# Attention with row maxima over pairs of banks, half of the causal masking on TensorE, and no loop

**Trace summary.** The page is one execution under the profiler, slowest core; times in us unless marked ns, Lnnn a source line. Parts: engine busy times, 40 slices in busy tenths (PEclk is TensorE's granted clock), DMA queues, the critical chain, the costliest instruction groups (busy, mean ns, idle before and its releaser), DMA issues. The chain is left out here.

```text
span 822.4 us, 16432 instructions
## 1 busy us (share of the span) xinstructions
PE 686.4 (83%) x4276; PEld 319.9 (39%) x4324; DVE 541.7 (66%) x1718; ACT 460.9 (56%) x1002; POOL 224.0 (27%) x329
## 2 busy tenths in 40 slices
PE   0844397999999979999989999999987889968992
PEld 0522021333333323333333333333323766746672
DVE  3998396888888858888868888888500758210111
ACT  1454003777777747767757767767875554323440
POOL 8557000121122111121121221221222001760553
PEclk9976555999999989999999999999998859998996
DMA  6234522010110110210210101200081501443430
GB/s 112 80 140 139 174 86 83 19 55 26 65 57 27 62 63 14 71 38 36 72 45 32 67 24 55 69 5 2 3 210 45 114 1 40 141 136 124 141 108 16
DMA packets 65321, 57.47 MB, mean 70 GB/s; under 512 B 31569, under 2 KB 58962, under 8 KB 62928
## 3 DMA queue, kind: packets, MB, share of 16 engines
q1 hardware_dynamic: 54080, 48.08, 19.0%
q0 software_dynamic: 2560, 6.03, 2.0%
q10 hardware_dynamic: 8592, 2.30, 1.3%
HBM read 34.65 MB, written 21.64 MB: 68 GB/s over the span
## 5 line engine op out<-in xcount | busy, mean ns | idle before, releaser
L818 ACT ACTIVATE probs<-psum 128x512 f32<-128x512 f32 (+3 forms) x768 | 323.5, 498 | 147.7 <-PE psum L728 118.9
L707 PE MATMUL psum<-KS,QS 72*128 72x512 bf16 (+3 forms) x768 | 245.2, 350 | 45.3 <-PEq L293 20.2
L872 DVE CUSTOM_DVE_ANT_0 psum<-psum,causal 128x128 f32<-128x128 f32 (+3 forms) x512 | 246.1, 503 | 39.4 <-PE psum L707 38.2
L728 PE MATMUL psum<-QS,KS 128*128 128x512 bf16 (+3 forms) x720 | 217.8, 330 | 6.4 <-ACT probs L818 5.4
L876 DVE TENSOR_REDUCE firstmax<-psum 128x1 f32<-128x512 f32 x256 | 175.9, 687 | 52.4 <-PE psum L707 51.9
L743 PE MATMUL psum<-probs,VS 128*32 128x512 f32 (+3 forms) x1536 | 166.7, 506 | 8.3 <-issue 7.5
L685 POOL TENSOR_SCALAR_AFFINE_SELECT probs<-probs 128x512 f32<-128x512 f32 x128 | 81.4, 636 | 319.8 <-ACT probs L818 319.8
L728 PEld LDWEIGHTS psum<-QS,KS 128*128 128x128 bf16 x768 | 73.1, 97 | 190.4 <-ACT probs L818 135.9
L707 PEld LDWEIGHTS psum<-KS,QS 72*128 72x128 bf16 x768 | 74.6, 99 | 130.3 <-DVE rowmax L872 42.9
L872 DVE DVE_READ_ACCUMULATOR2_ANT rowmax<- 128x1 f32 x512 | 71.7, 140 | 0.6
L1236 POOL DMA_INDIRECT sorted_rows<-rowbuf,slot x32 | 31.5, 985 | 69.4 <-DVE slot L1427 59.9
(11 more groups left out here) (160 smaller groups left out, 613.3 us busy)
## 6 DMA issues: line engine op xcount, KB each, us to landing
QS<-q_parts SPq DMA_DIRECT2D x48, 192.0 KB
KS<-k_parts SPq DMA_DIRECT2D x48, 192.0 KB
sorted_rows<-empty SPq DMA_DIRECT2D x1, 4112.0 KB, 17.8
w_s<-in_L_ffn_w_dram SPq DMA_DIRECT2D x16, 256.0 KB, 4.6
VS<-v_columns SPq DMA_DIRECT2D x16, 236.0 KB
q_parts<-parts SPq DMA_DIRECT2D x8, 384.0 KB, 2.6
k_parts<-parts SPq DMA_DIRECT2D x8, 384.0 KB, 3.3
v_columns<-vwin SPq DMA_DIRECT2D x8, 334.0 KB, 3.7
```

The lines of the kernel that those rows point to most:

```text
L707: pe.matmul(rows[buf][:, 0:w], QS[0:STACK, g, h, qt * P:(qt + 1) * P], KS[0:STACK, g, h, c * 512:c * 512 + w], start=True, stop=True).then ...
L728: pe.matmul(cols[c % COLS][:, 0:n], KS[:, g, h, kt * P:(kt + 1) * P], QS[:, g, h, q0:q0 + n], start=True, stop=True).then_inc(s_cols, 1)
L818: act.activation(probs[:, r % 4, h, 0:n], cols[(r * HG + h) % COLS][:, 0:n], ACT.Exp).then_inc(s_exp, 1)
L872: dve.tensor_tensor_reduce(tile, tile, causal[:, 512 - n:], 1.0, MASKED, ALU.add, ALU.max, rowmax[:, w, qt, h:h + 1]).then_inc(s_max, 1)
```

**Timings so far.**

| what | before |
|---|---|
| median of 3 runs | 824.39 us |
| profiled execution, span | 822.4 us |
| PE busy | 686.4 us (83%) |
| VectorE (DVE) busy | 541.7 us (66%) |
| ScalarE (ACT) busy | 460.9 us (56%) |
| GpSimd (POOL) busy | 224.0 us (27%) |
| L818 exponentials | 323.5 us |
| L872 masked row maxima | 246.1 us |
| L876 plain row maxima | 175.9 us |

**Task.**

```
x = L0_attn_x                                   # 4 x 1024 x 128 f32
y = layernorm(layernorm(x), ln_w, ln_b)         # 16 heads of 8
q, k, v = y @ wq, y @ wk, y @ wv                # per head
scores = q @ k.T / sqrt(8) + causal             # 1024 x 1024 per head, 64 heads in all
attn = softmax(scores) @ v
x = x + layernorm(x) + attn @ wo
x = x + mixture_of_experts(layernorm(x))        # 8 experts, capacity, shared fallback; not touched
```

**Change tried.** Row scores go into pairs of banks (two heads each, 4 banks in two pairs), and VectorE takes one reduction over both heads. For query tiles 1, 3, 5 and 7 the causal term is put into the bank by a matmul of the identity with a bf16 triangle, ahead of the scores; the others keep the masked maximum on VectorE, one head at a time. The candidates are joined, negated, in one reduction. The negated maxima of all eight tiles are turned in one 96-row transpose instead of eight of 12 rows, and the output transposes share the ring of pairs. One output bank is left instead of two. All 16 groups are written out without a loop, and 37 row units of pairs (of 24 per group) run in the opening, instead of 84 single ones (of 48 per group).

```
-LEAD = 3
-SHARES = (2, 1, 0, 1)
-TURN_LAG = 9
-ROWS = 3
+LEAD = 13
+BEFORE_TURN = 2
+MASKED_BY_PE = (1, 3)
...
+def row_units(tiles):
+
+    wide = [(qt, False, hs) for qt in range(tiles // 2, tiles) for hs in range(2)]
+    last = [(qt, True, hs) for hs in range(2) for qt in sorted(range(tiles), key=lambda t: -(t % 4))]
+    out = []
+    while wide or last:
+        out += last[:1] + wide[:1] + last[1:2]
+        wide, last = wide[1:], last[2:]
     return out
+
+def unit_width(unit):
+
+    return (unit[0] % 4 + 1) * P if unit[1] else 512
+
+def unit_cost(unit):
+
+    return 2 * unit_width(unit) + (400 if unit[1] and unit[0] % 4 not in MASKED_BY_PE else 150)
...
+    ring = rows(0, 0, NU) + rows(1, 0, BEFORE_TURN) + [("turn", 0)] + rows(1, BEFORE_TURN, LEAD)
...
+        work = rows(i + 1, LEAD, NU) + rows(i + 2, 0, BEFORE_TURN)
+        work += [("turn", i + 1)] * (i + 1 < groups) + rows(i + 2, BEFORE_TURN, LEAD)
...
+                if i > 0 and (k, h) == (1, 2):
+                    ring.append(("out", i - 1, 1))
+                    done += out_cost
+                if (k, h) == (ends[0] + 2, 0):
+                    ring.append(("out", i, 0))
+                    done += out_cost
...
-        rows = [psum[:, i] for i in range(ROWS)]
-        cols = [psum[:, ROWS + i] for i in range(COLS)]
-        outs = [psum[:, 6], psum[:, 7]]
+        cols = [psum[:, 4 + i] for i in range(COLS)]
+        outs = psum[:, 7]
...
+                def row_piece(buf, j, u):
+
+                    g = j % G
+                    qt, last, hs = units[u]
+                    n = unit_width(units[u])
+                    k0 = (qt + 1) * P - n if last else 0
+                    for x in range(2):
+                        h, bank = 2 * hs + x, psum[:, 2 * buf + x]
+                        seeded = last and qt % 4 in MASKED_BY_PE
+                        if seeded:
+                            pe.matmul(bank[:, n - P:n], identb[:], triangle[:], start=True, stop=False, skip_group_check=True)
+                        piece = pe.matmul(bank[:, 0:n], QS[0:STACK, g, h, qt * P:(qt + 1) * P],
+                                          KS[0:STACK, g, h, k0:k0 + n], start=not seeded, stop=True, skip_group_check=True)
+                    piece.then_inc(s_rows, 1)
+
+                def turn_maxima(buf, j):
+                    pe.wait_ge(s_negm, j + 1)
+                    pe.transpose(psum[0:MROWS, 2 * buf].bitcast(BF16)[:, 0:P], negm[:, j % 2].rearrange("p c h t -> p (c h t)"),
+                                 identb[:]).then_inc(s_mturn, 1)
...
+                def fill(n):
+
+                    x = ring[n]
+                    if n >= 2:
+                        before = ring[n - 2]
+                        if before[0] == "row":
+                            pe.wait_ge(s_max, before[1] * NU + before[2] + 1)
+                        elif before[0] == "turn":
+                            pe.wait_ge(s_mrow, before[1] + 1)
+                        else:
+                            pe.wait_ge(s_norm, 2 * before[1] + before[2] + 1)
...
+                def values(i, k):
+                    g, R = i % G, i * NR + k
+                    qh, kt, q0, n = rounds[k]
+                    if kt == 0 and 2 * i + qh > 0:
+
+                        pe.wait_ge(s_oevac, 2 * i + qh)
...
-                step(0, 0, G, None)
-                with pe.Fori(0, B - 1) as b:
-                    for g in range(G):
-                        step(*plus(b, g + 1), G, (b, g))
+                for i in range(GROUPS):
+                    for k in range(NR):
+                        values(i, k)
+                        j, r = divmod(i * NR + k + AHEAD, NR)
+                        for h in range(HG):
+                            if j < GROUPS:
+                                col(j, r, h)
+                            for n in slots[i, k, h]:
+                                fill(n)
...
+                            if h == 1 and k in ends:
+                                evac(i, ends.index(k))
...
+                    c = cand[:, j % 2, qt, 2 * hs:2 * hs + 2, 0 if last else 1]
+                    pair = psum[:, 2 * buf:2 * buf + 2, 0:n]
+                    if last and qt % 4 not in MASKED_BY_PE:
+                        wait_apart(dve, s_rows, j * NU + u + 1, s_passed_dve)
+                        for x in range(2):
+                            ins = dve.tensor_tensor_reduce(pair[:, x], pair[:, x], causal[:, 512 - n:], 1.0, MASKED, ALU.add, ALU.max,
+                                                           c[:, x:x + 1])
+                        ins.then_inc(s_max, 1)
+                    else:
+                        dve.wait_ge(s_rows, j * NU + u + 1)
+                        dve.reduce_max(c, pair, AX.X).then_inc(s_max, 1)
+
+                def join(j):
+
+                    dve.wait_ge(s_max, (j + 1) * NU)
+                    dve.tensor_reduce(negmax[:, j % 2].rearrange("p h t -> p t h"), cand[:, j % 2], AX.X, ALU.max,
+                                      negate=True).then_inc(s_whole, 1)
...
+                for n, x in enumerate(ring):
+                    if x[0] == "row":
+                        maxima(n % 2, *x[1:])
+                        if x[2] == 0 and x[1] > 0:
+                            join(x[1] - 1)
```

More of the change, by code:

```diff
@@ L42, in attention_plan @@
             rounds.append((qh, kt, q0, (qh + 1) * half - q0))
[L44 to L85, removed]
-    return out
+    return rounds
@@ new lines, in attention_plan, with rows @@
+def attention_plan(rounds, units, groups, HG):
+    NR, NU = len(rounds), len(units)
+    def rows(j, u0, u1):
+        return [("row", j, u) for u in range(u0, u1)] if j < groups else []
+    ring = rows(0, 0, NU) + rows(1, 0, BEFORE_TURN) + [("turn", 0)] + rows(1, BEFORE_TURN, LEAD)
+    slots = {None: range(len(ring))}
+    ends = [max(k for k, r in enumerate(rounds) if r[0] == qh) for qh in range(2)]
+    out_cost = 1000
+    total = sum(unit_cost(u) for u in units) + 2 * out_cost
+    for i in range(groups):
+        work = rows(i + 1, LEAD, NU) + rows(i + 2, 0, BEFORE_TURN)
+        work += [("turn", i + 1)] * (i + 1 < groups) + rows(i + 2, BEFORE_TURN, LEAD)
+        cost = []
+        for k in range(NR):
+            for h in range(HG):
+                cost.append(rounds[(k + AHEAD) % NR][3] + 150 + (2 * rounds[k][3] if h == 0 else 0))
+        whole, spent, done, at = sum(cost), 0, 0, 0
+        for k in range(NR):
+            for h in range(HG):
+                begin = len(ring)
+                if i > 0 and (k, h) == (1, 2):
[4 more added lines that the diff above has]
+                    done += out_cost
+                spent += cost[HG * k + h]
+                while at < len(work):
+                    need = unit_cost(units[work[at][2]]) if work[at][0] == "row" else 0
+                    if (done + need / 2) * whole > spent * total:
+                        break
+                    ring.append(work[at])
+                    done += need
+                    at += 1
+                if (k, h) == (NR - 1, HG - 1):
+                    ring += work[at:]
+                slots[i, k, h] = range(begin, len(ring))
+    slots["end"] = range(len(ring), len(ring) + 1)
+    ring.append(("out", groups - 1, 1))
+    return ring, slots
@@ L110, in build @@
     assert D == P and H * HD == P and S % 512 == 0
[L112 to L120, removed]
+    rounds = attention_rounds(S)
+    units = row_units(T)
+    ring, slots = attention_plan(rounds, units, B * G, HG)
+    NR, NU = len(rounds), len(units)
     diag = [r for r, (qh, kt, q0, n) in enumerate(rounds) if kt * P == q0]
@@ L328, in _ @@
                                    base=0, pattern=[[-1, P]], channel_multiplier=1).then_inc(s_init, 1)
+                pool.wait_ge(s_init, 4)
+                pool.tensor_copy(triangle[:], causal[:, 512 - P:]).then_inc(s_init, 1)
                 def add(b):
@@ L541, in attention @@
     B, S, D, H, HD, HG, G, T, VW, VWIN, STACK = (L[n] for n in "B S D H HD HG G T VW VWIN STACK".split())
[L542 to L546, removed]
-    HQ = 512
[L548 to L573, removed]
+    rounds, units, ring, slots, NR, NU, diag = (L[n] for n in "rounds units ring slots NR NU diag".split())
+    GROUPS = B * G
+    HQ = 512
+    NT = HQ // P
+    NLD = 2 * PARTS + 1
+    MROWS = PARTS * HG * T
+    ends = [max(k for k, r in enumerate(rounds) if r[0] == qh) for qh in range(2)]
+    place = {n: at for at, ns in slots.items() for n in ns}
+    turn_at = {place[n]: (x[1], n % 2) for n, x in enumerate(ring) if x[0] == "turn"}
     with ExitStack() as ctx:
@@ L617, in _, with load_maxima @@
             def _(sp):
[L618 to L633, removed]
-                for g in range(G):
-                    sp.sem_inc(s_ml[g], 16)
+                def load_maxima(j):
+                    sp.wait_ge(s_mrow, j + 1)
+                    for p in range(PARTS):
```

(234 more changed lines are left out.)

168 lines of the change are left out of this document (52 added, 116 removed).

**Forecast.** TensorE was taken as the nearest limit in steady attention, VectorE in the opening. Net 1.8 us over 15 groups added 27 us, against 18 us removed (jumps and opening): +9 us, so 833 us, range 808 to 852.

**After the run.** Run time went up by 7.9%.

The changed kernel took 889.83 us (median of 4 runs, 887.15 to 894.47), the kernel before 825.03 us beside it: ratio 1.0785, 95% interval 1.076 to 1.0809. The profiled execution spans 885.4 us. The time lies well outside the range of 808 to 852 us.

What follows compares the result with a forecast made beforehand.

Steps and rivals of the forecast that it cites:

- the turn's wait: At the turn of the maxima, two units behind a group's end, TensorE waits in order for GpSimd's fifth step: 2 us per group.
- the looser VectorE ring gives back 2 us per group: In the attention stage, the looser VectorE ring was to give back about 2 us of older waits per group.
- Eight us in the opening: The opening, bound by VectorE, covers 1.54 groups of row maxima instead of 1.75, each cheaper: 8 us saved.
- Less work on VectorE: Pairs need one reduction instead of two, and eight masked maxima become four plain pairs: 2 to 3 us less per group.
- The loop's jumps: The attention loop's two jumps back cost time on every engine; written out, some 10 us go.
- Seeding on TensorE, less the turns saved: Per group TensorE gets sixteen 128-column seeding matmuls and loses seven turning transposes: about 1 us added.
- The single output bank: With one output bank instead of two, the value product waits for ScalarE's copy: 0.8 us added per group.
- The forecast's fast case, 808 us: TensorE's waits at the turn and the copy fall into existing waits, so only the jumps and the opening count: 808 us.

**Why the prediction was wrong.**

It forecast 833 us and the kernel took 889.8 us. The direction held, the range did not.

- **The main cause of the slowdown is the place of the turn of the row maxima**, two row units behind the end of a group of four heads. (The turn is the transpose on TensorE that makes rows of the maxima; a row unit is the scores of two heads for one query tile.) TensorE comes to the turn before GpSimd's five-step split is done and waits, 2.66 us at nearly every turn and 39.6 us over 15 turns; behind 10 of these turns its clock then falls to 1.2 GHz for a while, which makes the group about 1.5 us longer (35.8 us from turn to turn instead of 34.3). With the join moved some 7 us ahead of the turn, and the turn left in its slot, the changed kernel took 850.2 us, 39.6 us less (the same figure as the wait's by coincidence: the waits for VectorE grew by 22 us at the same time, and the clock rose from 0.96 to 0.98). With only an early turn put into the kernel before, that kernel took 905.6 us instead of 824.0 us.
- **Two steps of the sum failed, by similar amounts.** The kernel before, with only its loop written out, took 814.5 us; the changed kernel took 75.3 us more, where the forecast had 19 (27 us added in 15 groups, 8 us saved in the opening). Measured from turn to turn at full clock, a group takes 30.6 us in the kernel before, written out, 32.1 us in the changed kernel with the early join, and 34.3 us in the changed kernel as it is. So the turn's wait made 2.3 us, where 2 had been charged, and all the rest made 1.5 us more per group, where 0.2 us less had been forecast; the slow clock comes on top.
- **The first: the turn's wait, charged at 2 us per group, with nothing for the clock.** The forecast saw the wait, from a join and a GpSimd step 1.4 us apart. The wait was 2.66 us, since TensorE reached the turn at 441.1 us, before VectorE had begun the join (441.41 us), and the slow clock came on top: the mean from the first to the last value product was 0.96, against 1.00 in the kernel before, written out, some 20 us of work in 551 us. In all the turn cost 2.3 us per group and its clock another 1.5 us in two groups of three, instead of 2 us. In the trace of before the mean clock of the stage was 0.99, and its low rows (0.62 and 0.52 from 296 to 304 us, 0.84 and 0.74 from 424 to 432 us) stood at the holes of the loop's jumps; that was the sign that a hole costs more than its length. The Trainium skill, page "TensorE: Matmul & The Clock Gate", section "HAM oscillation — how this bites in real kernels", describes a kernel in which a wait for a DMA in each step throttles the array again each time, so that the return to full speed is paid over and over. The trace agrees in part, here with waits for another engine: the clock was 0.67 in the 4 us behind the turn at 443.75 us, and stayed full behind the turns at 231.87 and 303.40 us.
- **The second: "the looser VectorE ring gives back 2 us per group", 30 us in all.** The ring is the set of PSUM buffers through which TensorE hands row scores to VectorE. There was no such sum to give back. In the trace of before TensorE's matmuls waited for VectorE's maxima for 15.6 us from 140 to 600 us, 1 us per group:

```profile
PE psum L707 <- DVE firstmax L876: 9.2, 44, 0.3
...
PE psum L707 <- DVE rowmax L872: 6.4, 29, 0.3
```

In the changed kernel the same kind of wait was 11.2 us, beside the stall at the turn. With the stall out of the way it grew to 33.4 us in 500 us (11.6 + 8.3 + 7.3 + 6.2); in the kernel before, written out, it was 9.8 us in 480 us (6.8 + 3.0). A buffer of the ring is now held for 1.22 us by one reduction, and there are two of them instead of three. By these lists, 23.6 us of the 35.7 us by which the variant with the early join (850.2 us) stays behind the kernel before, written out (814.5 us), are such waits; that the smaller ring causes them is argued and was not tried alone. Of the rest, seeding is 4.4 us by its own run; the single output bank (4.4 us of waits for ScalarE's copy in the same list) and the ring's place in the order were not tried one by one.

- **"Eight us in the opening" failed.** The first value product began at 143.2 us, against 141.4 us, and 142.5 us in the kernel before, written out. VectorE's work did get less, 30.4 us instead of 36.0 us from 92 to 136 us. But the first turn of the maxima ran at 128.9 us where it had run at 122.6 us, and the exponentials began at 135.5 us after 134.1 us. What took VectorE's place as the limit is open: it waited 8.3 us there for matmuls into its pairs of banks, and with the first turn at 129.8 us, four row units later, the value products began at 143.3 us as well.
- **Less work on VectorE: half right.** Its busy time fell by 19.9 us, 1.2 us per group where 2 to 3 were counted, since a pair takes 1223 ns against 1374 ns for two. It did not show in the time, as VectorE then waited 119.4 us for TensorE in front of the pair reductions alone.
- **The loop's jumps: right.** The kernel before with its loop written out, and nothing else, took 814.5 us, 9.6 us less; "some 10 us" had been said. **Seeding on TensorE, less the turns saved, was charged at 1 us per group, which was too much.** Without seeding the variant with the early join took 845.8 us instead of 850.2 us, 0.3 us per group, VectorE's extra work included.
- **The single output bank, charged at 0.8 us per group, was near by the wait list:** for ScalarE's copy TensorE's matmuls waited 8.2 us and its weight loads 21.6 us over 15 groups, which overlap. It was not tried alone.
- **The forecast's fast case, 808 us, was added up slightly wrong:** 824.4 us less 10 and 8 is 806 us. Its condition, that the turn's wait falls into waits that are there anyway, did not hold.
- **Moving the turn alone does not mend it.** With the turn six units behind the end instead of two the kernel took 877.3 us: GpSimd's split moved with it, behind a mask that waits for the exponentials, and the rows of maxima came too late for the next group. The Trainium skill, page "TensorE: Matmul & The Clock Gate", section "Architectural detail: the array is 16× 32×32, not 1× 128×128", says that TensorE can pull weight loads ahead while the other engines keep strict order. The trace agrees for GpSimd, whose split began at 476.46 us, where the mask of 475.88 us with its 0.64 us was ending.

**What to carry to other kernels.**

For a step that crosses engines (reduce, join, split, transpose, copy, load), place the producer's side early and the in-order consumer late, and move them separately: look in each engine's own order at what stands ahead of its part. When a hole in TensorE is to be priced, read the granted clock behind the holes that the trace already has, and add it; a hole that comes back every period can cost more than half as much again. Before a sum counts on a wait going away, look up in the list of waits how much of it there is. Fewer and longer reductions in a ring with fewer buffers may empty an engine and still make the other one wait longer.

**What was not expected of the hardware.**

- A hole of 2.66 us in TensorE, ended at 443.75 us, was followed by half clock: 0.84, 0.50, 0.81 in windows of 2 us from 444 us on, then full. Behind other holes of 2.66 us, ended at 231.87 and 303.40 us, the clock stayed full.
- In the changed kernel with the early join two waits of 0.56 and 0.79 us, about 1 us apart, were followed by a fall of the clock in four groups: behind the turn at 389.46 us it read 0.80, 0.50 and 0.85 in windows of 2 us from 390 us on. Behind the same two waits in other groups (turns at 194.09 and 455.03 us) it stayed full.
- The kernel before was far more sensitive to the turn's place than thought: seven places earlier in its order cost 81.6 us, over 5 us per group, with 3.6 us of wait per turn (49.8 us over 14) and a mean clock of 0.92.
- One reduction over two banks of 512 took 1223 ns, two over one bank 687 ns each: only 151 ns are saved by the pair.
